# Moving the clamps of the square sums from VectorE to GpSimd, and reading the two halves of a rotated head in one operation

**Profile.** One profiled execution on the slowest core, in us unless ns is written; L12 is line 12 of the kernel. 1 busy time (PEld: TensorE's weight loads), 2 busy tenths in 40 slices (PEclk: granted clock), 3 DMA queues, 4 the chain that ended last, 5 costly groups with the idle time before them and its releaser, 6 DMA issues. The chain is left out here.

```text
span 710.7 us, 15996 instructions; the slowest of 8 cores (698.0 to 710.7 us)
## 1 busy us (share of the span) xinstructions
PE 627.1 (88%) x5727; PEld 354.0 (50%) x5727; DVE 536.4 (75%) x1118; ACT 448.0 (63%) x894; POOL 388.4 (55%) x359
## 2 busy tenths in 40 slices
PE   3727999999998987689997899999999999999985
PEld 2402233333332323256665556766666666666664
DVE  5646477787774766798886888889888888998862
ACT  4601366676664664356766767777777777777761
POOL 5500000222020032687885989789788887977840
PEclk9955599999996999999999999999999999999996
DMA  6633122324442220365233452454352464433210
GB/s 132 163 103 104 50 84 84 107 84 136 138 158 85 76 94 20 75 197 126 62 76 128 122 121 60 132 172 117 92 184 62 105 178 109 119 92 85 67 31 11
DMA packets 56614, 73.56 MB, mean 104 GB/s; under 512 B 11604, under 2 KB 37208, under 8 KB 55756
## 3 DMA queue, kind: packets, MB, share of 16 engines
q1 hardware_dynamic: 55184, 71.67, 36.7%
q10 hardware_dynamic: 840, 0.84, 0.4%
q0 software_dynamic: 512, 0.02, 0.0%
HBM read 54.80 MB, written 17.56 MB: 102 GB/s over the span
## 5 line engine op out<-in xcount | busy, mean ns | idle before, releaser
L1806 ACT ACTIVATE probs<-exp_ps 128x448 f32<-128x448 f32 x256 | 128.3, 545 | 106.1 <-PE exp_ps L1742 60.6
L1818 DVE TENSOR_REDUCE maxima<-max_ps 128x1 f32<-128x1024 f32 x112 | 134.7, 1216 | 69.1 <-PE max_ps L1710 41.0
L989 POOL TENSOR_TENSOR rn<-ss,minus_half 128x8 f32<-128x8 f32 x78 | 130.0, 1676 | 23.9 <-DVE ss L790 21.4
L996 POOL TENSOR_TENSOR t<-t 128x512 f32<-128x512 f32 x78 | 99.4, 1275 | 42.5 <-DVE t L817 41.8
L1905 POOL DMA_DIRECT2D qst<-mrow x16 | 8.6, 538 | 192.3 <-DVE mrow L1839 192.3
L1740 PE MATMUL exp_ps<-qst,kst 85*128 85x448 bf16 x256 | 83.4, 382 | 4.5 <-DMA qst<-mrow 3.6
L441 PE MATMUL proj_ps<-wqkv,xs 128*128 128x512 f32 x156 | 81.6, 606 | 2.9 <-DVE t L817 2.1
L1755 PE MATMUL acc_ps<-probs,vst 128*9 128x448 f32 x512 | 65.3, 584 | 3.8 <-ACT probs L1806 3.5
L815 DVE TENSOR_TENSOR t<-proj_ps,rot 128x512 f32<-128x512 f32 x78 | 53.5, 686 | 19.1 <-ACT sq L660 19.0
L1702 PE MATMUL max_ps<-kmx,qmx 32*128 32x512 bf16 (+1 forms) x256 | 49.1, 435 | 16.3 <-DMA band<-lines 12.2
L696 ACT ACTIVATE kT<-turn_ps 64x512 f32<-64x512 f32 x80 | 47.4, 592 | 12.5 <-PE turn_ps L458 9.6
(11 more groups left out here) (210 smaller groups left out, 1230.4 us busy)
## 6 DMA issues: line engine op xcount, KB each, us to landing
vw<-v_rows SPq DMA_DIRECT2D x38, 512.0 KB, 6.5
v_rows<-vals SPq DMA_DIRECT2D x40, 256.0 KB, 2.0
wqkv<-in_L_ffn_Wqkv SPq DMA_DIRECT2D x6, 1536.0 KB, 8.4
band<-lines SPq DMA_DIRECT2D x16, 288.0 KB
kst<-k_rows SPq DMA_DIRECT2D x16, 288.0 KB
ctx_rows<-y SPq DMA_DIRECT2D x14, 224.0 KB
wo_l<-in_L_ffn_Wo SPq DMA_DIRECT2D x6, 512.0 KB, 10.0
k_rows<-parts_k SPq DMA_DIRECT2D x8, 256.0 KB
```

The source lines that it names most:

```text
L989: pool.tensor_tensor(rn[:, c, :], ss[:, c, :], minus_half[:, 0:HC], ALU.pow)\
L996: pool.tensor_tensor(t1[:, c, :], t1[:, c, :], t2[:, c, :], ALU.add).then_inc(C["rot_summed"][c], 1)
L1806: act.activation(probs[step % PROBS][:, :], exp_ps[:, step % RING, 0:FRAME], ACT.Exp)\
L1818: dve.tensor_reduce(maxima[:, h % 2, qt, half:half + 1], max_ps[j % 2][:, :, :], AX.XY, ALU.max)\
```

**Old kernel.**

- time, median of 3 runs: 708.73 us (708.49 to 710.05)
- the profiled execution: its time, its span: 712.5 us, 710.7 us
- spans of the 8 cores: 698.0 to 710.7 us
- busy share of the span: TensorE, VectorE, ScalarE, GpSimd: 88%, 75%, 63%, 55%
- granted TensorE clock, by core: 0.941 to 0.964
- squares' clamp on VectorE (L790), from 430 to 590 us: shortest, median, longest: 171, 452, 962 ns
- waits from 430 to 590 us: GpSimd's powers (L989) for VectorE's clamp: 9.4 us in 5 waits
- the same: TensorE's weight loads for the scaled output `ob` (L869): 4.6 us in 8 waits
- the same: TensorE's weight loads for the queries copied by ScalarE (L682): 8.6 us in 8 waits

**Computes.**

```python
def l2norm(t):
    return t / jnp.maximum(jnp.linalg.norm(t, axis=-1, keepdims=True), 1e-12)
...
q = l2norm(q) * qs
k = l2norm(k) * ksc
q = q * cos * scale + rotate_half(q) * sin * scale      # rotate_half: concat([-x2, x1])
k = k * cos * inv + rotate_half(k) * sin * inv
out = local_attention(q, k, v)                          # sim = (q @ k) * QK_SCALE, QK_SCALE = 8
return out.transpose(0, 2, 1, 3).reshape(b, n, INNER) @ Wo
```

**Change tried.** The clamp becomes an operation of GpSimd just ahead of the power, without the factor QK_SCALE ** -2; the factor 8 goes into the query rows of the rotary table, which the host makes. The two half-width products of the rotary step become one, whose PSUM operand steps backwards from the upper half to the lower one.

```diff
@@ add_squares (VectorE)
                 dve.tensor_reduce(ss[:, c, :], sq[:, c, :].rearrange("p (h d) -> p h d", d=DH), AX.X, ALU.add)\
                    .then_inc(C["ss_ready"][c], 1)
-                after(dve, C["ss_ready"][c], i)
-
-                dve.tensor_scalar(ss[:, c, :], ss[:, c, :], 1e-24, QK_SCALE ** -2 if c < QC else 1.0,
-                                  ALU.max, ALU.mult).then_inc(C["ss_clamped"][c], 1)
@@ rotate (VectorE)
-                v = proj_ps[projection_of[kind, c, n] % 2][:, :].rearrange("p (h d) -> p h d", d=DH)
+                bank = proj_ps[projection_of[kind, c, n] % 2][:, :]
+                v = bank.rearrange("p (h d) -> p h d", d=DH)
...
                 dve.tensor_tensor(o1, v, table(first, 0, DH), ALU.mult)
-                dve.tensor_tensor(o2[:, :, 0:half], v[:, :, half:DH], table(first + 1, 0, half), ALU.mult)
-                dve.tensor_tensor(o2[:, :, half:DH], v[:, :, 0:half], table(first + 1, half, DH), ALU.mult)\
-                   .then_inc(C["rot_ready"][c], 1)
+                swapped = bass.AP(bank.tensor, bank.offset + half, [bank.ap[0], [DH, HC], [-half, 2], [1, half]])
+                by_half = rot[layer % 2][:, first + 1, t:t + 1, :].rearrange("p o (s d) -> p o s d", s=2)
+                dve.tensor_tensor(o2.rearrange("p h (s d) -> p h s d", s=2), swapped,
+                                  by_half.to_broadcast([P, HC, 2, half]), ALU.mult).then_inc(C["rot_ready"][c], 1)
@@ inverse_norms (GpSimd)
                 i = count(n, c)
+                after(pool, C["ss_ready"][c], i)
+                pool.tensor_scalar(ss[:, c, :], ss[:, c, :], 1e-24, None, ALU.max).then_inc(C["ss_clamped"][c], 1)
                 after(pool, C["ss_clamped"][c], i)
@@ rotary tables (host)
+    by_query = scale * f32(QK_SCALE)
+    rows = [np.concatenate([cos * by_query, cos * by_query], 1), np.concatenate([-sin * by_query, sin * by_query], 1),
             np.concatenate([cos * inv, cos * inv], 1), np.concatenate([-sin * inv, sin * inv], 1)]
```

More of the change, by code:

```diff
@@ L2100, in rotary_tables @@
     cos, sin, inv = np.cos(freqs), np.sin(freqs), f32(1.0) / scale
-    rows = [np.concatenate([cos * scale, cos * scale], 1), np.concatenate([-sin * scale, sin * scale], 1),
+    by_query = scale * f32(QK_SCALE)
+    rows = [np.concatenate([cos * by_query, cos * by_query], 1), np.concatenate([-sin * by_query, sin * by_query], 1),
             np.concatenate([cos * inv, cos * inv], 1), np.concatenate([-sin * inv, sin * inv], 1)]
```

**Estimate beforehand.** The prediction took TensorE to set the pace where the change acts. Gains of 3 us in the full rhythm, 1 to 2 between 270 and 430 us and 0.5 in the last unit made about 5 us: 704.0 us, between 698.5 and 708.8.

**After the run.** New time over old: 0.9844, so faster.

The changed kernel takes 697.93 us (median of 5 runs) against 710.05 us for the kernel before, timed beside it; the ratio of the runs is 0.9844, with a 95% interval of 0.981 to 0.9877. The time of before that stands ahead of the prediction, 708.73 us, becomes 697.7 us by that ratio: 11 us less. The profiled execution took 696.29 us, its span is 694.5 us, and the spans of its cores go from 687.9 to 694.5 us at granted clocks of 0.944 to 0.952. Runs of both kernels in which one die had a lower granted clock are left out of the ratios; on the chip of the experiments there were many, so the experiments are compared mainly by stretches within their traces, which are the same on every core.

What follows compares the result with a forecast made beforehand.

Steps and rivals of the forecast that it cites:

- TensorE sets the pace where the change acts: Full rhythm: TensorE busy 76.84 of 80 us, VectorE 70.05, GpSimd 68.74; TensorE idle only 0.8 us a unit.
- The gain per unit: Full rhythm: TensorE wins 0.2 to 0.25 us a unit from its 0.8 us idle time, 3 us over 13 units.
- VectorE loses 0.49 us four times a unit: VectorE, each unit: four clamps of 0.49 us removed; with the product saving, 2.5 of about 17.5 us less.
- The fused product takes 0.686 us, 0.14 less: Rotary step on VectorE: one product of 0.686 us replaces two of 0.415, saving 0.14 us four times a unit.
- GpSimd's clamp takes 0.25 us, and GpSimd does not fall behind: GpSimd, each unit: four added clamps cost 1.0 us against 2.8 us idle; earlier sums should keep it from falling behind.
- The rival that I named: GpSimd clamps of 0.4 us or more delay scaled keys and shifted scores, 0.3 us a unit: 714 us; slower-side chance 0.12.
- 1 to 2 us between 270 and 430 us, 0.5 us in the last unit: From 270 to 430 us, earlier bank release and scaled output give 1 to 2 us; the last unit, without overlap, 0.5.
- The sum: Whole kernel: gains in the full rhythm, from 270 to 430 us and in the last unit total about 5 us: 704 us.

**Why the kernel became faster, and more so than predicted.**

The kernel became 11 us faster (ratio 0.9844); 5 us were predicted. The main cause is that VectorE's clamp no longer waits for GpSimd. In the kernel before, the clamp of 128x8 sums took 0.171 us when GpSimd was idle and 0.49 us in the mean, as it ended only with GpSimd's running operation; ahead of the normalised input it took 0.95 us, and VectorE's later work (the normalised input, the scaled output, the hidden values) reached TensorE late. With a reciprocal of 0.203 us in its place, which GpSimd does not hold up, and no operation taken off VectorE, the time from the first to the last of 19 attending units (from one addition of the attention output to `y` to the last such, median of the cores) fell from 373.9 to 360.2 us. With the clamps moved to GpSimd alone it fell to 365.2, with the whole change to 364.2. So the removed hold-up is worth about 14 us, and GpSimd's clamps give 4.6 of them back: without any clamp the changed kernel's stretch is 359.6 us.

Point by point:

- **TensorE sets the pace where the change acts.** In part. From 430 to 510 us it is busy 77.8 of 80 us in the changed kernel and was 76.8 before, yet a unit became 0.73 us shorter over 12 units (244.57 to 235.83 us), against 0.8 us of visible idle time before. Idle time fell only from 3.16 to 2.22 us in 80.
- **The gain per unit, 0.2 to 0.25 us in the full rhythm, 3 us over 13 units.** This is the step that failed: the term was too small by a factor of about three (8.7 us over 12 units were measured). I took what TensorE can win from its idle time. But TensorE's records overlap: sixteen matmuls of the output projection fill 2.02 us, about 0.12 us each, while each record lasts 0.28. Behind the last matmul before a wait some 0.15 us of standing still therefore looks busy, by an estimate from those two figures. The traces bear it out: from the start of the sixth output projection to that of the eighteenth both kernels have the same 2591 matmul records at a granted clock of 1.00, and the time that these cover fell from 234.2 to 228.7 us, while the idle time fell from 9.0 to 7.0 (medians of the cores). So most of the gain came out of time that had looked busy. The better bound was on the other side, in the rows of the waits: weight loads stood 10.8 us in 8 units for the scaled output, the residual sum and the hidden values, and 3.4 us after the change.
- **VectorE loses 0.49 us four times a unit.** Right as a sum, wrongly read: I took the mean as the clamp's own duration. The row with 171, 452 and 962 ns was there and said that the operation waits for something. As a wait it also has a place: two of the four clamps stand just ahead of the normalised input, and the longest from 430 to 590 us (0.96 us) is among them. In the units in which GpSimd also scales the next layer's tables, VectorE's normalisation of the feed-forward input was held up as well, 0.93 us instead of 0.35; after the change it took 0.346 us in each of them. It was free also with the reciprocals in the clamps' place and still held up with the fused product alone, so the gain in these units holds a part that is its own, which no run separates.
- **The fused product takes 0.686 us, 0.14 less.** Right: it took 0.681 us, the step backwards costs nothing that can be seen. Alone it shortened the stretch by 3.4 us. With the clamps moved it gave 1.0 at most (365.2 to 364.2, less than the cores differ among themselves); VectorE then often waits there for ScalarE's squares (8.1 us in 160, 5.7 before), which is a reason that no run tests.
- **GpSimd's clamp takes 0.25 us, and GpSimd does not fall behind.** The duration was right, 0.256 us. That it does not fall behind was wrong: its idle time halved (11.3 to 5.5 us in 80), TensorE now waits 3.1 us in 8 units for the scaled keys, and leaving the clamps out gained 4.6 us. The rival that I named, clamps on the way to the scaled keys, exists, at about 0.25 us a unit; it was outweighed.
- **1 to 2 us between 270 and 430 us, 0.5 us in the last unit.** The time from the last input tile to the first addition fell by 1.6 us and the first five units by 1.4 (113.86 to 112.44): 3.0 us. The last unit, given 0.5, gained nothing: from its addition to the end it is 15.1 us in both, and the interval ahead of its addition grew from 15.2 to 15.9 us.
- **The sum.** 5 us predicted, 11 measured: 697.7 us on the scale of the prediction (695.3 to 700.0 by the interval), just below the range, whose lower end was 698.5. The direction and the waits for VectorE were right; the size, and that GpSimd would not fall behind, were not.

**What to carry to other kernels.**

If the shortest and the longest duration of one small operation differ by a factor of five, it is waiting inside its own record: look at what the other engines run when it ends. Such an operation should be changed into a form that is not held up, or moved. Here a reciprocal in its place, which does not clamp and only stands in for such a form, left the stretch from the first to the last addition at 360.2 us, 4 us shorter than the changed kernel with the clamp on the engine that had held it up; a clamp that is not held up was not found or tried. And a busy share of TensorE near one does not bound a gain, since its records overlap: read the waits of its weight loads too.

**What the runs showed of the hardware.**

- Not every operation of GpSimd holds VectorE up. Under the power of 128x8 (1.66 us) the clamp took at most 0.175 us in 119 executions; under the 128x512 additions, subtractions and products it waited for their end (0.196 to 1.123 us in 360 executions, each ending 0.025 to 0.033 us behind the end of a GpSimd operation). The Trainium skill, page "SBUF — State Buffer", section "Who interferes with whom", has whoever issues first hold the pair for the whole instruction; for the power, this measurement decides. Why, no run here shows.
- The hold-up goes both ways, and it moves. In the changed kernel the copy of the key window on VectorE (0.41 to 0.43 us in every execution before) is caught in 24 of 160 executions on the eight cores, with 0.80 to 1.39 us:

```profile
L827 DVE COPY kT<-kT x20: 416/420/1340, 290.3 to 660.3; 128x512 f32<-128x512 f32 x20
```

  and GpSimd's clamp is caught by that copy. From the timelines of the changed kernel, VectorE's copy and GpSimd's clamp:

```profile
502.82 0.42 DVE L827 COPY kT<-kT 128x512 f32<-128x512 f32 x1
```

```profile
503.00 0.34 POOL L985 TENSOR_SCALAR ss<-ss 128x8 f32<-128x8 f32 x1 [0.36 <-DVE ss L786]
```

  The clamp begins inside the copy, ends 0.10 us behind it, and takes 0.34 us instead of the median 0.24. On the eight cores 96 clamps began inside a copy and took 0.338 to 0.409 us; the other 528 took 0.230 to 0.259.
- One case stays open. VectorE's normalisation of the feed-forward input (128x128), begun 0.3 us into a table product of GpSimd, took 0.93 us and ended behind the next product; begun 0.55 us into one, in the changed kernel, it took 0.346 us (40 executions of each).
